# A fused RWKV and mixture-of-experts block: ranking, ring depths, second-layer lag and final norm groups rearranged

**Profiler page.** The page is one execution under the profiler, slowest core; times in us unless marked ns, Lnnn a source line. Parts: engine busy times, 40 slices in busy tenths (PEclk is TensorE's granted clock), DMA queues, the critical chain, the costliest instruction groups (busy, mean ns, idle before and its releaser), DMA issues.

```text
span 382.4 us, 9096 instructions
## 1 busy us (share of the span) xinstructions
PE 312.3 (82%) x2792; PEld 238.2 (62%) x2792; DVE 308.6 (81%) x958; ACT 219.1 (57%) x409; POOL 163.6 (43%) x173
## 2 busy tenths in 40 slices
PE   3776988899888998887875978999999999943940
PEld 1242673756747567475663767999899999941410
DVE  2899999999999999997998258788778888830792
ACT  1606658486583855838635355777777777730046
POOL 0000017245172451715427174777677677771000
PEclk9958999999999999999997899999999999995885
DMA  7302003031020310200103163324333323106716
GB/s 231 112 0 83 2 27 100 15 105 35 30 97 14 104 35 27 97 16 22 37 1 84 31 165 86 99 79 108 86 94 91 82 70 98 61 19 198 243 34 186
DMA packets 29545, 29.72 MB, mean 78 GB/s; under 512 B 4396, under 2 KB 25133, under 8 KB 29376
## 3 DMA queue, kind: packets, MB, share of 16 engines
q1 hardware_dynamic: 24960, 20.66, 19.4%
q0 software_dynamic: 4544, 8.54, 6.6%
HBM read 17.34 MB, written 12.75 MB: 79 GB/s over the span
## 4 chain that ended last, share of the span: by engine, by line
DVE 46%; PE 35%; ACT 6%; issue 6%; DMA 4%; POOL 1%; DVEq 0%; POOLq 0%; SPq 0%; ACTq 0%
PE ps L528 12%; PE ps L544 12%; DVE inverse L818 7%; PE ps L581 3%; DVE state L759 3%; ACT base L736 3%; DVE state L787 3%; DVE state L778 2%; PE ps L513 2%; PE ps L439 2%; DVE bst L874 2%; ACT x L627 2%; DVE both L810 1%; DVE aq L800 1%; DVE diff L763 1%
## 5 line engine op out<-in xcount | busy, mean ns | idle before, releaser
L1301 POOL DMA_INDIRECT routed_y<-ys,unit_id x78 | 82.8, 1061 | 33.3 <-issue 24.2
L1278 POOL DMA_INDIRECT sorted_x<-rows,slot x64 | 69.9, 1093 | 18.6 <-issue 18.5
L439 PEld LDWEIGHTS ps<-sh_raw,hid 128*128 128x128 f32 x512 | 66.3, 194 | 14.9 <-ACT hid L648 5.7
L439 PE MATMUL ps<-sh_raw,hid 128*128 128x128 f32 x512 | 68.5, 280 | 3.4 <-ACT hid L648 3.4
L648 ACT ACTIVATE hid<-ps 128x512 f32<-128x512 f32 x64 | 37.4, 597 | 39.6 <-PE ps L430 39.5
L528 PE MATMUL ps<-ux,rt_w 128*128 128x256 f16 x468 | 57.5, 273 | 0.8 <-ACT ux L701 0.8
L1194 DVE SCALAR_TENSOR_TENSOR hid_l<-hid,hid_h 128x512 f16<-128x512 f32 x78 | 54.2, 695 | 2.7
L544 PE MATMUL ps<-rt_w,hid_h 128*128 x624 | 56.2, 219 | 0.0
L544 PE MATMUL ps<-rt_w,hid_l 128*128 x312 | 54.2, 219 | 0.0
L430 PE MATMUL ps<-x1t,sh_w 128*128 128x512 f16 x192 | 52.5, 390 | 0.0
L544 PEld LDWEIGHTS ps<-rt_w,hid_h 128*128 128x128 f16 x624 | 49.5, 98 | 0.8
(11 more groups left out here) (155 smaller groups left out, 490.3 us busy)
## 6 DMA issues: line engine op xcount, KB each, us to landing
xs<-sorted_x SPq DMA_DIRECT2D x39, 132.0 KB, 2.4
stage<-in_w_rt SPq DMA_DIRECT2D x8, 512.0 KB, 3.4
rt_w<-routed_y SPq DMA_DIRECT2D x8, 512.0 KB, 7.3
xt<-in_xT SPq DMA_DIRECT2D x8, 256.5 KB, 3.1
out<-base SPq DMA_DIRECT2D x8, 256.0 KB, 2.3
routed_y<-ys,unit_id POOLq DMA_INDIRECT x78, 2.4
sorted_x<-pad SPq DMA_DIRECT2D x9, 132.0 KB
sh_raw<-in_w_sh SPq DMA_DIRECT2D x1, 1024.0 KB, 6.2
```

The source lines that it names most:

```text
L439: mm = nc.tensor.matmul(Y[:, t * C:(t + 1) * C], HID[f % 4][:, t * P:(t + 1) * P], sh_raw[:, 1, f * P:(f + 1) * P], start=(f == 0 and t == ...
L1278: g_.indirect_dma_start(sorted_x, bass.IndirectOffsetOnAxis(ap=slot[c.par][:, k, t:t + 1].bitcast(U32), axis=0), rows[c.par][:, t, :], Non ...
L1301: g_.indirect_dma_start(routed_y, bass.IndirectOffsetOnAxis(ap=unit_id[:, n % MR, k:k + 1].bitcast(U32), axis=0), ys[n % YR][:, k, :], Non ...
```

**Timings so far.**

| what | value |
|---|---|
| time, median of 3 runs | 386.12 us (384.33 to 388.9) |
| profiled execution, its own time | 384.32 us |
| its span | 382.4 us |
| busy: TensorE, VectorE, ScalarE, GpSimd | 312.3, 308.6, 219.1, 163.6 us |
| last shared product begins / first unit's transpose begins | 219.77 / 223.09 us |
| first layer of units 0 / 3 begins | 224.53 / 232.55 us |
| one unit on TensorE in the middle of the stage | 2.87 us (1.31 first layer, 1.34 second, the rest transposes) |
| last second-layer product begins / last GpSimd store begins | 339.10 / 344.41 us |
| loads of the results begin / their first sum begins | 346.68 / 350.68 us |
| one chunk's sum on TensorE, at full clock | 1.72 us |
| chunk 2's statistics on VectorE end / ScalarE's last row ends | 360.31 / 379.02 us |

**Computes.**

```python
def attention(x):
    xx = shift_by_one_token(x)
    k, v, r = (einsum('btc,dc->btd', x * m + xx * (1 - m), W) for m, W in mixes)
    wkv = wkv_scan(-exp(time_decay), time_first, k, v)     # stable exponential scan over t
    return einsum('btc,dc->btd', sigmoid(r) * wkv, W_output)

def ffn(x):                                                # D = 128, F = 512, E = 8, NS = 2, TOP_K = 2
    scores = sigmoid(x @ centroids.T)
    top_idx = top_k(sigmoid(x @ centroids.T + routing_bias), 2)
    combine = one_hot_sum(top_idx, softmax(scores[top_idx]))
    shared = sum_n(gelu(x @ Wfc_sh[n].T) @ Wproj_sh[n].T)
    routed = sum_e(combine[e] * (gelu(x @ Wfc_r[e].T) @ Wproj_r[e].T))
    return x + shared + routed

x = layernorm(x + attention(x))
x = layernorm(x + ffn(x))
```

**Modification.** It has five parts. In the last step the rank matmuls move behind the seventh first-layer product of the shared experts and ahead of the sixth second-layer product. The ring of loaded units has 8 buffers in place of 4. The second layer of a unit follows its first layer one unit sooner, with two buffers for the split halves in place of three. A pair's ids and weights are computed ahead of the split of its first unit. The final norm has groups of 3, 3 and 2 chunks in place of 6 and 2, and VectorE scales ten rows of 128 tokens in place of five.

```diff
--- before.py
+++ after.py
@@ -38,12 +38,12 @@
 OFF = [0, EARLY_UNITS]
 WORD = 8
 WORDS = -(-max(GU) // WORD)
-XR = 4
+XR = 8
 YR = 4
-HR = 3
+HR = 2
 BATCH = 2
 MR = 16
-FINAL = ((0, 6), (6, 8))
+FINAL = ((0, 3), (3, 6), (6, 8))
 EXPERT_BITS = E.bit_length() - 1
 EPS = 1e-5
 RSQRT_LINKS = 8
@@ -66,7 +66,7 @@
 LAST0, LAST1 = (Chunk(CHUNKS // 2 - 1, i) for i in range(2))
 
 
-LN = max(b - a for a, b in FINAL) * TILES
+LN = 2 * TILES * max(b - a for a, b in FINAL)
 
 
 def build(nc, xT, w_att, vecs, w_sh, w_rt, cent, bias, kf, kh, kid, out):
@@ -125,8 +125,8 @@
         bst = sb("bst", [P, LN, 6])
         ln_m, ln_d, ln_s, ln_q, ln_e, var_e, root, rs_a, rs_b, rstd, shift = (
             sb(name, [P, LN]) for name in ("ln_m", "ln_d", "ln_s", "ln_q", "ln_e", "var_e", "root", "rs_a", "rs_b", "rstd", "shift"))
-        f_rstd = [sb(f"f_rstd{i}", [P, LN]) for i in range(2)]
-        f_shift = [sb(f"f_shift{i}", [P, LN]) for i in range(2)]
+        f_rstd = [sb(f"f_rstd{i}", [P, LN]) for i in range(len(FINAL))]
+        f_shift = [sb(f"f_shift{i}", [P, LN]) for i in range(len(FINAL))]
         x1 = [sb(f"x1_{i}", [P, TILES, C]) for i in range(2)]
         base = sb("base", [P, NT, C])
         rows = [sb(f"rows{i}", [P, TILES, ROW]) for i in range(2)]
@@ -464,7 +464,7 @@
                     if f == 5 and c is not None:
                         attend_out(c)
                     if q is not None:
-                        if f == 1 and c is None:
+                        if f == 6 and c is None:
                             rank(q)
                         if f > 0:
                             shared_proj(q, f - 1)
@@ -556,7 +556,7 @@
             pe.wait_ge(table_ready, 1)
             words = expert_words(0)
             e = {}
-            for n in range(UNITS + 3):
+            for n in range(UNITS + 2):
                 g = int(n >= GU[0])
                 if n == GU[0]:
                     pe.wait_ge(table_ready, 2)
@@ -569,8 +569,8 @@
                     pe.wait_ge(base_done, CHUNKS)
                 if 1 <= n <= UNITS:
                     unit_fc(n - 1, e[n - 1])
-                if n >= 3:
-                    unit_proj(n - 3, e.pop(n - 3))
+                if n >= 2:
+                    unit_proj(n - 2, e.pop(n - 2))
 
             def sum_results(k):
 
@@ -719,13 +719,13 @@
                     ins.then_inc(u_ys[k], 1)
 
             act.wait_ge(proj_done, CHUNKS * SF)
-            for n in range(UNITS + 3):
+            for n in range(UNITS + 2):
                 if n < UNITS:
                     unit_xt(n)
                 if 1 <= n <= UNITS:
                     unit_gelu(n - 1)
-                if n >= 3:
-                    unit_y(n - 3)
+                if n >= 2:
+                    unit_y(n - 2)
 
             def finish(g, k):
 
@@ -736,7 +736,7 @@
                     nc.scalar.activation(row, row, ACT.Identity, bias=f_shift[g][:, j:j + 1],
                                          scale=f_rstd[g][:, j:j + 1]).then_inc(fin_act[k], 1)
 
-            for g in range(2):
+            for g in range(len(FINAL)):
                 for k in range(*FINAL[g]):
                     finish(g, k)
 
@@ -1211,9 +1211,9 @@
                 v.tensor_tensor(weight[:, to, :], unit_z[:, to, :], share, ALU.add).then_inc(u_meta, 1)
 
             for n in range(1, UNITS + 1):
-                unit_split(n - 1)
                 if (n - 1) % BATCH == 0:
                     unit_meta((n - 1) // BATCH)
+                unit_split(n - 1)
 
             def add_results(k):
 
@@ -1239,16 +1239,14 @@
                     row = base[:, k * TILES + t, :]
                     v.tensor_scalar(row, row, f_rstd[g][:, j:j + 1], f_shift[g][:, j:j + 1], ALU.mult, ALU.add).then_inc(fin_dve[k], 1)
 
-            for k in range(*FINAL[0]):
-                add_results(k)
-                final_stats(0, k)
-            final_norm(0, [])
-            for k in range(*FINAL[1]):
-                add_results(k)
-                final_stats(1, k)
-            final_norm(1, [])
-            for k in range(*FINAL[1]):
-                finish(1, k)
+            for g in range(len(FINAL)):
+                for k in range(*FINAL[g]):
+                    add_results(k)
+                    final_stats(g, k)
+                final_norm(g, [])
+                if g > 0:
+                    for k in range(*FINAL[g]):
+                        finish(g, k)
 
 
         @block.gpsimd
@@ -1308,7 +1306,7 @@
 
 
 PREP_K, PREP_MIX, PREP_ALL = 7, 11, 18
-FIN_ACT = [4, 4, 4, 4, 4, 4, 2, 1]
+FIN_ACT = [4, 4, 4, 3, 2, 2, 2, 1]
 
 
 # ---- launch: one core; the host only lays data out
```

**Effect.** The kernel now needs 1.3% less time.

The changed kernel took 381.90 us (median of 4 runs, 380.74 to 382.74) against 386.94 us for the kernel before beside it (384.33 to 388.9): a ratio of 0.9867, 95% interval 0.983 to 0.9903, or 5.1 us off (3.8 to 6.6). The profiled execution of it took 382.74 us, its slowest; that of the kernel before took 384.32 us, its fastest. So the two traces show less of a difference than the runs: spans of 380.9 and 382.4 us.

The account below looks back on a forecast made before the run. TensorE was taken to bound the routed units, waiting for the ranks ahead of them, with GpSimd's stores and then the final norm setting the end. Summed terms put 4.2 us off 386.12, giving 381.9 us; range 379.3 to 385.2.

Parts of the forecast that it names:

- The wait for the load: Routed units: fifth unit's load waits for the first pair's ids, costing TensorE 1.7 us once; net gain 1.3 to 1.5.
- the first unit's low half: Start of the routed units: a lag of two costs TensorE about 0.5 us, once, for this half.
- Eight buffers and earlier ids as the remedy: Routed units: both together remove TensorE's 1.7 us wait for the fifth unit's load.
- The queue behind the last unit: End of the routed units: GpSimd's store queue about 2.3 us less, TensorE's last product 0.5 us more.
- The middle of the stage: Routed units: low halves are done in time despite the shorter lag, so the rate stays 2.87 us a unit.
- the strongest way to slower: Routed units: shorter lag makes TensorE wait 0.3 us per unit over 37 units, about 393 us; chance of slower 0.06.
- The final norm as a tie between ScalarE's rows and VectorE's extra norm: Kernel's end: ScalarE's rows, ending at 379.02, no longer bind; VectorE ends at 378.8, a tie within half a us.
- The ranks: Last chunk's step: shared products start about 1.15 us sooner, the ranks' 0.3 us come back later; gain 0.85 us.
- VectorE's tables: Ahead of the routed units: about 0.9 us later, the last base sum landing just before the first unit needs it.

**Why the prediction came out right, and which terms were mis-sized.**

The main cause of the gain is that TensorE's wait for the load of the fifth routed unit is gone. That load had no free buffer before VectorE had computed the ids of the first pair of units, which stood behind the split of the first unit into a high and a low half (the ids ended at 228.88 and the load started at 229.08 us). With only the ids moved ahead of the split, the kernel took 383.93 us against 386.98, 3.2 us off (2.0 to 4.4), and the wait fell from 1.72 to 0.40 us in the profiled executions. The second cause is GpSimd's store queue behind the last unit. The shorter lag of the second layer cut it from 5.09 to 3.24 us, and by itself filled the same wait (0.27 us left): alone it took 382.65 against 386.62 us. As both remove the one wait, their gains do not add: with the lag, the ids moved and the deeper ring it was 382.82 against 386.98 us.

The prediction said 381.9 us, and 381.90 was measured. Its terms were less exact than that.

- The wait for the load, taken as 1.7 us once and as 1.3 to 1.5 us of gain, net of 0.5 us for the first unit's low half, which the shorter lag makes TensorE wait for: mis-sized. The difference of the two would have been 1.2 us, and the low half cost 0.2 us. The wait was read from one execution of the kernel before, its fastest run. Two kernels that leave the routed units as they were, one with only the final norm regrouped and one with only the ranks later, waited 2.30 and 2.61 us in their profiled executions, and the granted clock then stood at 0.50 (1.2 GHz) for some 3 us, so that a unit's first layer took 2.76 us in place of 1.48. Routed units and stores together needed 122.0 and 122.2 us there, 119.9 us where the clock held, and 117.2 us after the change. The Trainium skill, "TensorE: Matmul & The Clock Gate" (Part 1: The HAM clock gate), says that the default state is throttled and that activity releases the throttle. These two executions agree; the profiled one of the kernel before kept full clock through a wait of 1.72 us. The same section calls the number of slow matmuls at a kernel's start run-variable. The traces agree: over the first 50 us, where all eight kernels are the same, the mean granted clock was 0.83 to 0.93.
- Eight buffers and earlier ids as the remedy: the deeper ring was not needed. Eight buffers with the ids moved gave a ratio of 0.992, the ids moved alone 0.9918. Eight buffers with the ids in their old place were not tried and may remove the wait too.
- The queue behind the last unit, 2.3 us shorter for 0.5 us more on TensorE at the start and 0.5 us at the end: right in kind. It became 1.9 us shorter, and TensorE's stretch grew by 1.3 us (112.77 to 114.09 us when the lag was added to ids and ring). So the lag is worth some 0.6 us once the ids come in time, by one trace of each.
- The middle of the stage stays at 2.87 us a unit with the shorter lag: right, 2.88 us, and the strongest way to slower, a wait for the low halves in every unit, did not come about: 0.2 us, once.
- The final norm as a tie between ScalarE's rows and VectorE's extra norm: right. The last scaled row came 18.69 us behind chunk 2's statistics after the change and 18.71 us before; with only the norm regrouped the ratio was 0.9999 (0.9978 to 1.0021).
- The ranks, 0.85 us: the step is right in kind, its size is not settled by the times. The shared products did start 1.0 us sooner against the last chunk's logits (2.52 in place of 3.56 us), but TensorE is at half clock for most of the time right behind and reaches full clock at different times from execution to execution. So the first routed product came 19.68 us behind the logits with all changes and 19.28 us before. With the time lost at half clock taken out, the traces give an estimate of 0.4 to 0.9 us for the ranks. With the ranks moved alone the means of all twelve executions were 386.08 against 386.63 us, within the noise. VectorE's tables, forecast 0.9 us later, came 2.1 us later against the logits (18.45 in place of 16.39 us) and cost TensorE nothing: its pause ahead of the first unit was 1.23 us after and 1.31 us before.

The prediction's terms for the ranks, the wait and the store queue add up to 0.85 + 1.2 + 1.8 = 3.85 us, or 4.2 with the 1.5 us that it put for the second. Both lie within the interval of the measured 5.1 us (3.8 to 6.6), so the distance says little; the wait's second cost, the clock, is in neither. That the central value came out to the tenth of a us is owed to the noise: the first set of runs of the kernel before had a median of 386.12 us and the set beside the changed kernel 386.94.

How often the clock dips behind the wait in unprofiled executions stays open. That the kernel before's profiled execution (384.32 us), in which it held, is faster than all but one of 38 further executions of that kernel (384.18 to 389.74 us) speaks for a dip in most, but does not show it. A run that keeps the wait and fills it with other matmuls was not tried.

**What to carry to other kernels.**

When TensorE waits once for a load, look at what the load's issue waited for: here moving four short VectorE operations ahead removed most of the wait with the buffer ring as it was. Price a TensorE wait by the wait and by what the granted clock does behind it, and read both from more than one execution. Two changes that remove the same wait should be timed alone and together, as their gains do not add.

**What the runs showed of the hardware.**

Three kernels with the same code in the routed units were profiled once each. One kept full granted clock through a wait of 1.72 us, while waits of 2.30 and 2.61 us at the same place in the others ended at 0.50, and the first layer of a unit behind them took 2.76 us in place of 1.48. In the last chunk's step, full clock came 6.4 us behind the logits in one execution and 8.2 us in another with the same order of TensorE's work there, and the routed units started 18.62 and 19.68 us behind the logits.
